# A kernel with two attentions, an expert layer and a feed-forward: an output projection in 16-bit halves, straight code for loops, work ahead of the last stage

## What was changed

- First attention: `o` and `u_out` are kept as fp16 high and low halves and each head's product becomes three. VectorE writes `o_raw` in fp32 (two buffers of one unit each), ScalarE copies it into the high half, and the low half is subtracted by GpSimd in units 0 to 4 of even batches and 5 to 7 of odd ones, by VectorE in the others. The loop over the batches is written out. Scatters go one at a time over eight units in place of two at a time over four. The router's moments, rows, turn, logits and softmax stand at other units, and its rows have two buffers throughout.
- Feed-forward: its weights are split at the start of the second attention; the moments of chunks 0 to 2, the norms of chunks 0 and 1, and the transpose and split of chunk 0 are done in the second attention's last batches. The loop over chunks is written out, and moments and norms run three chunks ahead in place of two.

```diff
-HEADS = (0, 4, 7, 10, 16), (0, 4, 8, 12, 16)
+HEADS = (0, 5, 10, 16)
+LOW_POOL = (0, 1, 2, 3, 4), (5, 6, 7)
+LOW_DVE = tuple(tuple(k for k in range(8) if k not in units) for units in LOW_POOL)
...
-    o = sb("o", [P, H0, S], FP32)
+    o_raw = sb("o_raw", [P, 2, 512], FP32)
+    o = sb("o", [P, 2, H0, S], F16)
     g_split = sb("g_split", [P, 2, H0, D], F16)
-    u_out = sb("u_out", [P, H0, D], FP32)
+    u_out = sb("u_out", [P, 2, H0, D], F16)
...
-    def is_last(i):
-        return fixed(i) and i == B // 2 - 1
+    def o_of(hl, k):
+        c = k // 2
+        return o[:, hl, :, 64 * c:64 * c + 64].rearrange("p h (k s j) -> p k s h j", k=2, s=2)[:, :, k % 2, :, :]
+    def o_raw_of(k):
+        return o_raw[:, k % 2, :].rearrange("p (k h j) -> p k h j", k=2, h=H0)
+    def o_split(engine, b, par, k):
+        for done, units in ((o_low_pool, LOW_POOL), (o_low_dve, LOW_DVE)):
+            count = sum(1 for unit in units[par] if unit <= k)
+            if count:
+                engine.wait_ge(done, len(units[0] + units[1]) * (b // 2) + par * len(units[0]) + count)
     def rows_of(i):
-        return y_last if is_last(i) else y
-    def periods(engine, body, start=lambda i: None):
-        for b in range(-1, 6):
-            body(b, b % 2, b // 2)
-        with engine.Fori(3, 7) as i:
-            start(i)
-            body(2 * i, 0, i)
-            body(2 * i + 1, 1, i)
-            start(None)
-        start(7)
-        for b in range(14, 20):
+        return y[:, i % 2, :, :]
+    def periods(body):
+        for b in range(-1, B + 4):
             body(b, b % 2, b // 2)
...
+        def low_o(b, par, k):
+            if k in LOW_POOL[par]:
+                pool.wait_ge(o_high, at(b, UNITS, k + 1))
+                g.tensor_tensor(o_of(1, k), o_raw_of(k), o_of(0, k), ALU.subtract).then_inc(o_low_pool, 1)
...
-                pool.wait_ge(put_ready, at(i, 1, 1))
-                settle(pool, settled)
-            for t, k in ((part, 0), (part, 1)):
-                g.indirect_dma_start(out=slots_dram, out_offset=bass.IndirectOffsetOnAxis(ap=put[:, k, t:t + 1], axis=0),
-                                     in_=rows_of(i)[:, t, :], in_offset=None, bounds_check=E * CAP - 1,
-                                     oob_is_err=False).then_inc(put_done, 16)
+                pool.wait_ge(put_ready, i + 1)
+            t, k = part // 2, part % 2
+            g.indirect_dma_start(out=slots_dram, out_offset=bass.IndirectOffsetOnAxis(ap=put[:, k, t:t + 1], axis=0),
+                                 in_=rows_of(i)[:, t, :], in_offset=None, bounds_check=E * CAP - 1,
+                                 oob_is_err=False).then_inc(put_done, 16)
...
+                if u == 0 and is_in(b, 2, B + 2):
+                    low_o(b - 2, n, UNITS - 1)
+                if u and is_in(b, 1, B + 1):
+                    low_o(b - 1, 1 - n, u - 1)
                 if u == 1 and is_in(b, -1, B - 1):
                     spread(b + 1, 1 - n)
                 if u == 5 and is_in(b, -1, B - 2):
                     root(b + 2)
-                if u == 0 and n == 0 and is_in(b, 4, 18):
-                    route_scale(i - 2)
-                if u >= 4 and n == 1 and is_in(b, 5, 20):
-                    scatter(i - 2, u - 4)
-                if u == 4 and fixed(b) and b == 17:
-                    route_scale(B // 2 - 1)
+                if u == (4 if b == 17 else 5) and n == 1 and is_in(b, 3, 18):
+                    route_scale(i - 1)
+                if u >= 6 and n == 1 and is_in(b, 5, 20):
+                    scatter(i - 2, u - 6)
+                if u < 6 and n == 0 and is_in(b, 6, 20):
+                    scatter(i - 3, u + 2)
             if is_in(b, -1, B - 2):
                 low_xs(b + 2, n)
             if fixed(b) and b == 0:
                 late_constants()
-        periods(pool, body)
+        periods(body)
+        for part in range(2, 8):
+            scatter(B // 2 - 1, part)
...
+        def high_o(b, k):
+            act.wait_ge(o_ready, at(b, UNITS, k + 1))
+            if k % 4 == 0 and past(b, 1):
+                act.wait_ge(proj_full, at(b, 2, k // 4 - 1))
+            s.activation(o_of(0, k), o_raw_of(k), ACT.Copy).then_inc(o_high, 1)
...
+                if u == 0 and is_in(b, 2, B + 2):
+                    high_o(b - 2, UNITS - 1)
+                if u and is_in(b, 1, B + 1):
+                    high_o(b - 1, u - 1)
+                if u == 1 and n == 0 and is_in(b, 4, 20):
...
-                if past(b, 1):
-                    dve.wait_ge(proj_full, at(b, 2, k // 4 - 1))
-            c = k // 2
-            d.tensor_tensor(o[:, :, 64 * c:64 * c + 64].rearrange("p h (k s j) -> p k s h j", k=2, s=2)[:, :, k % 2, :, :],
-                            aux[:, :].rearrange("p (k h j) -> p k h j", k=2, h=H0),
-                            num[:, par, 2 * k:2 * k + 2, :].rearrange("p k (h j) -> p k h j", h=H0),
+            if k >= 2:
+                o_split(dve, b, par, k - 2)
+            elif past(b, 1):
+                o_split(dve, b - 1, 1 - par, k + UNITS - 2)
+            d.tensor_tensor(o_raw[:, k % 2, :], aux[:, :], num[:, par, 2 * k:2 * k + 2, :].rearrange("p k q -> p (k q)"),
                             ALU.mult).then_inc(o_ready, 1)
+        def low_o(b, par, k):
+            if k in LOW_DVE[par]:
+                dve.wait_ge(o_high, at(b, UNITS, k + 1))
+                d.tensor_tensor(o_of(1, k), o_raw_of(k), o_of(0, k), ALU.subtract).then_inc(o_low_dve, 1)
...
+            d.scalar_tensor_tensor(x, proj[:, 0:2 * D].rearrange("p (t n) -> p t n", t=2), OUT_SCALE, x,
+                                   ALU.mult, ALU.add).then_inc(x_updated, 1)
...
-                if u == 1 and spread:
-                    route_rows(i - 2)
-                if u == 4 and spread:
+                if u == (3 if b == 17 else 4) and opens:
+                    route_moments(i - 1)
+                if u == (5 if b == 17 else 7) and opens:
+                    route_rows(i - 1)
+                if u == 3 and spread:
                     read_logits(i - 2)
-                if u == 6 and spread:
+                if u == 5 and spread:
...
-        def project_out(b, part):
-            tile, unit = part // 4, part % 4
-            first, end = HEADS[1 - tile][unit:unit + 2]
-            if part == 0 and past(b, 1):
-                pe.wait_ge(x_updated, at(b, 1, 0))
-            if fixed(b) and b == 0 and part == 0:
-                pe.wait_ge(u_ready, 4)
-            if unit == 0:
-                pe.wait_ge(o_ready, at(b, UNITS, 4 + 4 * tile))
+        def project_out(b, par, tile, part):
+            first, end = HEADS[part:part + 2]
+            if part == 0:
+                if tile == 0 and past(b, 1):
+                    pe.wait_ge(x_updated, at(b, 1, 0))
+                if fixed(b) and b == 0:
+                    pe.wait_ge(u_ready, 4)
+                o_split(pe, b, par, 4 * tile + 3)
+            out, tokens = proj[:, P * tile:P * tile + P], slice(P * tile, P * tile + P)
             for h in range(first, end):
-                last = t.matmul(proj[:, P * tile:P * tile + P], o[:, h, P * tile:P * tile + P], u_out[:, h, :],
-                                start=(h == 0), stop=(h == H0 - 1))
+                t.matmul(out, o[:, 0, h, tokens], u_out[:, 0, h, :], start=(h == 0), stop=False)
+                t.matmul(out, o[:, 0, h, tokens], u_out[:, 1, h, :], start=False, stop=False)
+                last = t.matmul(out, o[:, 1, h, tokens], u_out[:, 0, h, :], start=False, stop=(h == H0 - 1))
...
-                if u < 4:
-                    if second:
-                        project_out(b - 2, u + 4)
-                elif u > 4:
-                    if before:
-                        project_out(b - 1, u - 4)
+                if 1 <= u < 4 and second:
+                    project_out(b - 2, n, 1, u - 1)
+                if u > 4 and before:
+                    project_out(b - 1, 1 - n, 0, u - 5)
                 beside(u, 2)
-                if u == 4 and before:
-                    project_out(b - 1, 0)
                 if u == 6 and more:
                     transpose_maxima(b + 1)
+                if u == 0 and spread:
+                    turn_rows(i - 2)
...
+        x_constants(pool)
+        for c in range(3):
+            x_root(pool, c)
...
+        weights_high(act)
...
+                if h == 13 and b == B - 1:
+                    x_high_part(act, work[0], 0)
...
+        weights_low(dve)
...
+                if s == 8 and b == B - 2:
+                    dve.wait_ge(side_done, beside("out", 1))
+                    x_moments(dve, chain, 0)
+                if s == 8 and b == B - 1:
+                    x_norm(dve, 0)
+                    dve.wait_ge(side_done, beside("out", 3))
+                    x_moments(dve, chain, 1)
+                if s == 14 and b == B - 1:
+                    x_low_part(dve, work[0], 0)
+                if s == 0 and b == B:
+                    x_norm(dve, 1)
```

(198 more changed lines are left out.)

80 lines of the change are left out of this document (30 added, 50 removed).

## The program it belongs to

```python
x = L0_attn_hidden_states                                    # (16, 256, 128) fp32
x = x + _L0_attn_ref(_layernorm(x), w_q, w_k, w_v, w_o)      # 16 heads of 64, local and dilated mask
x = x + _L0_ffn_ref(_layernorm(x), gamma, beta, Wr, W12, W3) # router, top 2 of 8 experts, capacity 1280
x = x + _L1_attn_ref(_layernorm(x), Wq, bq, ..., Wo, bo)     # 16 heads of 8
x = x + _L1_ffn_ref(_layernorm(x), w1, b1, w2, b2)           # gelu(x @ w1 + b1) @ w2 + b2, 512 wide
...
        attn = jax.nn.softmax(scores.astype(jnp.float32), axis=-1).astype(q.dtype)
        out = jnp.einsum('bhqk,bkhd->bqhd', attn, v).reshape(B, S, H * Dh)
        return out @ w_o
```

## Where the time went without the edit

| | before |
|---|---|
| median of 3 runs | 1136.91 us (1130.34 to 1137.74) |
| profiled execution | 1137.2 us, span 1135.6 us |
| TensorE busy | 944.4 us (83%) |
| VectorE busy | 819.0 us (72%) |
| ScalarE busy | 685.6 us (60%) |
| GpSimd busy | 494.1 us (44%) |
| mean granted TensorE clock | 0.932 |
| first attention, up to its last `put` | 0 to 544.1 us |
| first product of the experts' stage | about 563 us |
| last residual of the second attention | 1059.0 us |

### One profiled run, no edit

One profiled execution on the slowest core, in us unless ns is written; L12 is line 12 of the kernel. 1 busy time (PEld: TensorE's weight loads), 2 busy tenths in 40 slices (PEclk: granted clock), 3 DMA queues, 4 the chain that ended last, 5 costly groups with the idle time before them and its releaser, 6 DMA issues. The chain is left out here.

```text
span 1135.6 us, 26573 instructions
## 1 busy us (share of the span) xinstructions
PE 944.4 (83%) x9152; PEld 703.0 (62%) x9152; DVE 819.0 (72%) x1905; ACT 685.6 (60%) x1320; POOL 494.1 (44%) x610
## 2 busy tenths in 40 slices
PE   4889999998989898985158998892599999998487
PEld 3577888887978787974136665561245555554265
DVE  4676678788888888756247777772689889883485
ACT  3576666676667676651046667661167777777385
POOL 4353444647464655563511100114777777730132
PEclk9799999999999999998589999996579999999699
DMA  8232322212212122201132332101111111110012
GB/s 185 64 94 64 78 67 71 54 44 60 45 50 49 50 47 53 51 18 38 56 92 83 119 93 74 56 33 52 45 39 51 51 50 51 49 38 2 1 29 47
DMA packets 104592, 65.11 MB, mean 57 GB/s; under 512 B 17715, under 2 KB 100116, under 8 KB 104496
## 3 DMA queue, kind: packets, MB, share of 16 engines
q1 hardware_dynamic: 88128, 45.46, 16.3%
q0 software_dynamic: 5760, 13.02, 3.6%
q10 hardware_dynamic: 10608, 5.37, 1.7%
HBM read 29.43 MB, written 18.87 MB: 43 GB/s over the span
## 5 line engine op out<-in xcount | busy, mean ns | idle before, releaser
L440 POOL TENSOR_TENSOR prob_l<-prob,prob_h 128x512 f16<-128x512 f32 x128 | 148.6, 1161 | 206.0 <-ACT prob_h L515 145.2
L1654 ACT ACTIVATE prob<-bank 128x512 f32<-128x512 f32 x256 | 148.3, 609 | 54.8 <-PE bank L1841 54.8
L1740 DVE TENSOR_REDUCE stat<-bank 128x2 f32<-128x512 f32 x256 | 163.9, 682 | 15.9 <-PE bank L1851 13.9
L512 ACT ACTIVATE prob<-bank,mask 128x512 f32<-128x512 f32 x128 | 88.0, 688 | 88.4 <-PE bank L921 86.1
L966 PE MATMUL bank<-u_out,o 128*128 128x128 f32 x1024 | 136.8, 277 | 0.2 <-DVE o L680 0.2
L646 DVE TENSOR_TENSOR q<-bank,q 128x512 f16<-128x512 f32 x128 | 87.7, 687 | 60.2 <-ACT q L503 59.0
L966 PEld LDWEIGHTS bank<-u_out,o 128*128 128x128 f32 x1024 | 125.1, 193 | 1.6 <-DVE o L680 0.4
L921 PE MATMUL bank<-q,xk 128*128 128x256 f16 x768 | 106.0, 275 | 5.9 <-DMA q<-m_neg 5.6
L651 DVE TENSOR_REDUCE stat<-bank 128x4 f32<-128x512 f32 x128 | 86.0, 686 | 19.5 <-PE bank L900 18.2
L938 PE MATMUL bank<-prob_h,comb 128*128 128x256 f16 x512 | 91.1, 273 | 8.4 <-POOL prob_l L440 8.4
L680 DVE TENSOR_TENSOR o<-bank,num 128x512 f32<-128x512 f32 x128 | 87.3, 682 | 13.9 <-PE bank L951 13.2
(11 more groups left out here) (235 smaller groups left out, 2530.7 us busy)
## 6 DMA issues: line engine op xcount, KB each, us to landing
comb<-xs SPq DMA_DIRECT2D x128, 64.0 KB, 2.1
comb<-rows SPq DMA_DIRECT2D x128, 64.0 KB, 2.3
slots<-zeros ACTq DMA_DIRECT2D x5, 1024.0 KB, 5.8
x_raw<-slots SPq DMA_DIRECT2D x7, 640.0 KB, 5.7
w_raw<-in_w SPq DMA_DIRECT2D x8, 512.0 KB, 3.8
expert_out<-y POOLq DMA_DIRECT2D x16, 256.0 KB, 3.9
rows<-xs SPq DMA_DIRECT2D x64, 32.0 KB
w_raw<-in_w SPq DMA_DIRECT2D x32, 64.0 KB, 3.7
```

Source lines behind the costliest of these rows:

```text
L440: g.tensor_tensor(prob_l[:, u % 2, :], prob[:, u % 2, :], prob_h[:, u % 2, :], ALU.subtract).then_inc(low_ready, 1)
L512: s.activation(prob[:, u % 2, :], scores[u % 2][:, :], ACT.Exp, bias=mask[:, u:u + 1], scale=SM0)
L1654: s.activation(prob[:, h % (2 * PG1), :], scores[n % 3][:, :], ACT.Exp, scale=SM1).then_inc(prob_ready, 1)
L1740: d.tensor_reduce(stat[:, j % 2, h % PG1, h // PG1, :], bank_of("max", j, h)[:, :].rearrange("p (t k) -> p t k", t=2), AX.X, ALU.max).then ...
```

## Timing with the edit

Run time went up by 1.9%.

The changed kernel takes 1157.54 us (median of four runs, 1155.32 to 1158.67), the kernel before 1137.33 us: a ratio of 1.019 with a 95% interval of 1.0147 to 1.0233. It is slower, by about 2%.

The account below looks back on a forecast made before the run. TensorE was taken as the first attention's bound, joined by VectorE at about 93% after the split. The terms 15 + 3 + 9 - 1 = 26 us gave 1111 us, from 1093 to 1127 us.

Parts of the forecast that it names:

- Three 16-bit products in place of one in fp32: First attention's output projection: 0.165 us a head against 0.225 takes 31 us off TensorE; VectorE at about 93%, 15 us kept.
- GpSimd's 64 subtractions: First attention: low halves at 1.16 us each, 74 us over some 470 us, on GpSimd, busy 50.1 of 100 us.
- TensorE is busy for 95.6 of 100 us: First attention: TensorE is nearly never free, against VectorE at 83.3, ScalarE at 68.2 and GpSimd at 50.1 us.
- The strongest way to the other side: First attention: loaded VectorE and GpSimd set the pace, 2 us more a batch, 1157 us; slower by over 1%: 0.06.
- Loop written out, single scatters, router moved: First attention and its tail: straight code, single scatters between subtractions, router's chain a few steps earlier, together 3 us saved.
- Feed-forward: 9 us less, 1 to 2 us more in the second attention: The 9.2 us wait before the feed-forward's first product: preparation moves ahead, saving 9 us, costing the second attention 1 to 2.

## Afterwards

### Why the prediction was wrong

The prediction was 1111 us, from 1093 to 1127 us, and faster with a chance of 0.82. The kernel takes 1157.5 us. The main cause is the 128 subtractions that make the low halves of `o`: without them the changed kernel takes 1121.2 us, with them 1157.5 us, so they cost 36.3 us. Without VectorE's 64 it takes 1145.3 us, without GpSimd's 64 1133.6 us; the two savings are 12.2 and 23.9 us. The costs are, if anything, larger, as the three kernels that leave subtractions out spend 3.5 us of GpSimd's time on clearing the low halves instead. The subtractions cost so much because they keep VectorE from handing TensorE its inputs: in the eight batches of the first attention between the maxima of the seventh and of the fifteenth TensorE stands 37.9 us, 35.0 of them for tiles that VectorE writes, where it stood 13.7 us in all in the kernel before. It is busy for 227.8 us in both (227.79 and 227.85), so the 24.2 us that these batches lose are all such waiting.

| kernel | time, us | eight batches, us | VectorE busy in them, us |
|---|---|---|---|
| before | 1137.3 | 241.5 | 200.9 |
| projection back in fp32 | 1122.2 | 243.4 | 200.1 |
| no subtractions | 1121.2 | 235.3 | 197.9 |
| without GpSimd's | 1133.6 | 245.4 | 219.7 |
| without VectorE's | 1145.3 | 251.5 | 212.6 |
| fp32, 64 spare ones on VectorE | 1138.9 | 260.8 | 224.6 |
| all on GpSimd | 1156.4 | 263.8 | 224.6 |
| after | 1157.5 | 265.7 | 232.9 |

The columns of the batches are of one execution each. That of "without VectorE's" was 9 us faster than its median, that of "projection back in fp32" 5 us faster, and that of "64 spare ones on VectorE" 5 us slower.

- **Three 16-bit products in place of one in fp32 take 31 us off TensorE, and half of it is kept, 15 us, as VectorE only rises to 93%.** This is the step that failed. The split was to win 15 us; against the same kernel with the projection back in fp32 (1122.2 us) it lost 35.3 us. The shares were near enough (VectorE was busy for 88% of batches that had become longer), but room on an engine was taken for free time. VectorE was already busy for 83% of the time, and of the 13.7 us that TensorE stood in eight batches 8.0 were for one of its tiles. Its work was tried by itself: 64 spare subtractions on VectorE beside the fp32 projection, for whose results nobody waits, cost 16.7 us.
- **GpSimd's 64 subtractions are on an engine with half its time free.** The prediction charged nothing for them but their busy time, and this term is the dearer half, 23.9 us. Without them VectorE is busy 13.1 us less in eight batches (232.8 and 219.7 us), for the same work. Its instructions that outlast the shortest of their line account for 12.8 us of this (28.9 and 16.1 us): they are stretched while a GpSimd instruction runs, as two norm instructions that took 1.42 us behind a subtraction and 0.59 us without one. TensorE then stands 11.3 us less for two of VectorE's tiles, the low halves of the queries and the normalised rows, and is busy 8.8 us less for the same products, at a granted clock of 1.00 in place of 0.96. Both together are 20.1 of the 20.3 us by which the eight batches shorten. GpSimd's own queue isn't seen to hold them back: in the changed kernel no wait of TensorE or VectorE in the eight batches is put down to a tile that GpSimd writes.
- **TensorE is busy for 95.6 of 100 us, so what is taken off it shortens the first attention.** The product's price was right: 15 passes start within 0.83 us (306.85 to 307.68 us in the trace), 0.055 us each and 0.166 us a head, against an estimate of 0.165. That TensorE is the bound was right for a part. With the copies and all three products but no subtraction, TensorE is busy 13.5 us less in eight batches than with the fp32 projection (218.5 and 232.0 us, where the estimate gives 15.4), and the batches are 8.1 us shorter. With the fp32 projection TensorE is busy for 29.0 of the 29.0 us of some batches; the batches between have gaps. Of the whole kernel little of this is left, 1121.2 us against 1122.2 us: the kernel without subtractions reaches the eight batches 10.5 us later, 3.6 us of it where it clears the low halves. So the half that the prediction kept of TensorE's saving is near what the even batches show; what was wrong is that the subtractions could be had within it.
- **The strongest way to the other side** was that VectorE and GpSimd, loaded with subtractions, become the pace at 2 us more a batch: 1157 us. The outcome is this one, which was given a chance of 0.06, but that 1157 us met the time is luck: eight batches lost 3.0 us each, and the gains elsewhere, put at 12 us (the terms of the prediction's own sum give 11), were 15 us with the projection back in fp32. Nor is its reason, that each unit's product waits for a low half, the whole of it: with nobody waiting for the results 64 subtractions on VectorE still cost 16.7 us.
- **Loop written out, single scatters, router moved: 3 us.** With the projection back in fp32 the first attention is 6.8 us shorter, to the experts' first normalised tile (556.3 and 563.1 us), in an execution that was 5 us faster than its median. None of it is in the eight batches, which take 243.4 us (241.5 before); 3.4 us are in the stretch behind the last batch's maxima, the others ahead of the eight. The term is of the right order, as far as one execution shows, but the batches that had been the loop gave nothing.
- **Feed-forward: 9 us less, 1 to 2 us more in the second attention.** The second attention took 2.4 us more. The feed-forward took 16.6 us less: 7.5 us ahead of its first product, and 8.8 us from the first to the last gelu, which the prediction had not counted. Of the 8.8 us, 5.4 us are in the first two chunks, where in the kernel before TensorE stood 3.22 us for the second chunk's norm and the granted clock was 0.63 after the wait ahead of the stage. Moments and norms now run three chunks ahead and the loop is written out; which of the two gives the rest wasn't tried.

What stays open is why a VectorE subtraction, which takes 0.69 us, costs only 0.2 to 0.26 us (12.2 / 64 and 16.7 / 64), how much ScalarE's copies cost in the early batches, and how much of the loss the lower clock made by itself.

### What to carry to other kernels

An engine that is busy for 95% of a stage need not be its only bound, where it exchanges tiles with engines that are busy for over 80%: ask of each of them what one more instruction costs before work is moved from the first to the others. Here three 16-bit products in place of one in fp32 won 8.1 us in eight batches while the subtractions were left out, and with them the whole kernel lost 35.3 us against the fp32 projection. An idle GpSimd isn't free either: its elementwise work on SBUF is partly paid by VectorE, and moving all of VectorE's share over to it left the time as it was (1156.4 and 1157.5 us).

### What the runs showed of the hardware

- Two norm instructions of 128x127 on VectorE took 0.59 us alone and 1.42 us behind a GpSimd subtraction. A VectorE instruction of two columns a partition, which takes 0.17 us at its shortest, took 1.17 us beside one:

```profile
239.42 1.17 DVE L652 TENSOR_SCALAR var_eps<-meanvar 128x2 f32<-128x2 f32 x1
239.42 1.14 POOL L448 TENSOR_TENSOR prob_l<-prob,prob_h 128x512 f16<-128x512 f32 x1 [0.36 <-ACT prob_h L533]
```

- A VectorE instruction with one input in PSUM kept its time beside such a subtraction, 0.69 us:

```profile
318.98 1.15 POOL L454 TENSOR_TENSOR o<-o_raw,o 128x512 f16<-128x512 f32 x1
319.10 0.69 DVE L675 TENSOR_TENSOR q<-bank,q 128x512 f16<-128x512 f32 x1
```

- The granted clock of the eight batches fell from 1.00 to 0.96 (0.95 with all on GpSimd) and stood at 0.99 and 1.00 in the kernels without GpSimd's subtractions. In the changed kernel a product of 256 columns starts every 0.11 us at 320.2 us and every 0.21 us at 321.8 us, the upper and the lower level of 2.4 and 1.2 GHz, after TensorE had stood 2.10 us for VectorE's `q` up to 319.85 us. Its 2410 products of the eight batches kept it busy for 227.8 us at 0.96 and for 219.0 us at 1.00.
